# Attention over edges: other lags between the steps of a supertile, messages and maxima three supertiles at a time, unchecked column loads, index loads issued at another place

### Which function is being tuned?

```python
q = (x @ Wq).reshape(N, 4, 8); k = ...; v = ...
scores = jnp.einsum('ehd,ehd->eh', q[dst], k[src]) * inv_sqrt_d
m = jax.ops.segment_max(scores, dst, num_segments=N)
e = jnp.exp(scores - m[dst])
denom = jax.ops.segment_sum(e, dst, num_segments=N)
msg = jax.ops.segment_sum(e[:, :, None] * v[src], dst, num_segments=N)
attn_out = msg / jnp.maximum(denom, 1e-16)[:, :, None]
```

### Which lines change?

Five parts, all in the attention: (1) the lags and the order of the steps inside a slot are others on VectorE, ScalarE and TensorE; (2) `at_message`, `at_shift` and `at_prob` treat three supertiles in one instruction, and the gather of a slot group then waits once for all three; (3) the column load of VectorE has no bounds check, and loads ten columns at the head of a turn; (4) SyncE issues a group's index load three slots earlier in its order; (5) the semaphore counts follow. The diff is whole.

```diff
--- before.py
+++ after.py
@@ -433,6 +433,15 @@
                     column[0:1, bass.ds(at_first, n)], engines=[mybir.EngineType.DVE], min_val=0, max_val=largest)
                 return [None] * skip + list(found)
 
+            def state_columns(here, before):
+
+                at_first, n = (before[1] * UA, UA + 1) if before else (here[1] * UA, 1)
+                _, found = nc.values_load_multi_w_load_instructions(
+                    off_state[0:1, bass.ds(at_first, n)], engines=[mybir.EngineType.DVE], min_val=0, max_val=NA - 2,
+                    skip_runtime_bounds_check_because="open_at clamps the nodes to NP before it divides them by 64")
+                found = list(found)
+                return (found[0:UA], found[1:UA + 1]) if before else ([None] * UA, [None] * (UA - 1) + found)
+
             def add_window(p, k, source, credit, bank, itg, it, u, column=None):
                 g = number(itg, u)
                 window = acc[0:k, bass.ds(window_column(it, u) if column is None else column, W)]
@@ -586,7 +595,7 @@
                 dve.wait_ge(at["kv_stored"][s], 16 * len(range(s, NQ, 4)))
             dve.wait_ge(at["q_stored"], 32)
             do(V.memset(starts[:, :, ST:ST + 1], -BIG))
-            for name, r in (("expanded", C), ("score_step", 2 * C), ("scanned", 2 * C), ("diffed", 1), ("msg_ready", UA),
+            for name, r in (("expanded", C), ("score_step", 2 * C), ("scanned", 2 * C), ("diffed", 1), ("msg_ready", UA // C),
                             ("merge_step", 4), ("merged", C)):
                 dve.sem_inc(at[name], r)
             other = flat(Q)[:, 0:S * T].rearrange("p (s t) -> p s t", s=S)
@@ -659,19 +668,16 @@
                 dve.wait_ge(at["backed"], n + 1)
                 dve.wait_ge(at["scattered"], C * (n + 1))
                 got = psum[:, 4, 0:T * HB].rearrange("p (t k) -> p t k", t=T)
-                for i in range(C):
-                    V.tensor_tensor(at_msg[:, u + i, :, ATS:ATS + HEADS], got[:, :, i * HEADS:(i + 1) * HEADS],
-                                    first[:, bass.ds(it * UA + u + i, 1), :].rearrange("p a t -> p (a t)").unsqueeze(2)
-                                    .to_broadcast([P, T, HEADS]), ALU.mult)
+                V.tensor_tensor(at_msg[:, u:u + C, :, ATS:ATS + HEADS], got.rearrange("p t (i h) -> p i t h", i=C),
+                                first[:, bass.ds(it * UA + u, C), :].unsqueeze(3).to_broadcast([P, C, T, HEADS]), ALU.mult)
                 V.tensor_tensor(diff[:, :, :], score[:, b, :, :], got, ALU.subtract).then_inc(at["diffed"], 1)
 
             def at_message(itg, it, u):
-                g = number(itg, u, UA)
                 dve.wait_ge(at["probed"], chunk(itg, u, UA) + 1)
-                heads = at_msg[:, u, :, 0:ATS].rearrange("p t (h d) -> p t h d", h=HEADS)
+                heads = at_msg[:, u:u + C, :, 0:ATS].rearrange("p u t (h d) -> p (u t) h d", h=HEADS)
                 V.tensor_tensor(heads[:, :, :, 0:DH],
-                                at_rows[:, u, :, QC:KV].rearrange("p t (h d) -> p t h d", h=HEADS),
-                                heads[:, :, :, DH:DH + 1].to_broadcast([P, T, HEADS, DH]),
+                                at_rows[:, u:u + C, :, QC:KV].rearrange("p u t (h d) -> p (u t) h d", h=HEADS),
+                                heads[:, :, :, DH:DH + 1].to_broadcast([P, C * T, HEADS, DH]),
                                 ALU.mult).then_inc(at["msg_ready"], 1)
 
             def at_merge_peaks(itg, it, u, a):
@@ -702,27 +708,28 @@
                 V.tensor_tensor(running, term(0), term(1), ALU.add).then_inc(at["merged"], 1)
 
             def at_turn(here, before):
-                columns = lagging_columns(here, before, off_state, 7, UA, NA - 2)
+                sums_at, peaks_at = state_columns(here, before)
                 for u in range(UA):
-                    now, last, third, fourth, fifth, seventh = (back(here, before, u, k, UA) for k in (0, 1, 3, 4, 5, 7))
-                    if seventh:
-                        at_merge_peaks(*seventh, columns[u])
+                    now, second, fifth, sixth, seventh, eighth, ninth = (
+                        back(here, before, u, k, UA) for k in (0, 2, 5, 6, 7, 8, 9))
+                    if ninth:
+                        at_merge_sums(*ninth, sums_at[u])
+                    if second:
+                        at_products(*second)
+                    if u % C == 1 and seventh:
+                        at_message(*seventh)
                     if now:
                         at_expand(*now)
-                    if last:
-                        at_products(*last)
+                    if second:
+                        at_score(*second)
                     if u % C == 2 and fifth:
-                        at_shift(*fifth)
-                    if last:
-                        at_score(*last)
-                    if u % C == 1 and fourth:
-                        at_scan(*fourth)
-                    if seventh:
-                        at_merge_sums(*seventh, columns[u])
-                    if u % C == 1 and fourth:
-                        at_scan_back(*fourth)
-                    if fifth:
-                        at_message(*fifth)
+                        at_scan(*fifth)
+                    if eighth:
+                        at_merge_peaks(*eighth, peaks_at[u])
+                    if u % C == 0 and sixth:
+                        at_shift(*sixth)
+                    if u % C == 2 and fifth:
+                        at_scan_back(*fifth)
             sweeps(dve, n_at, at_turn, 0, open_at, NIA)
 
 
@@ -954,11 +961,18 @@
                 sp.wait_ge(at["window_step"], (w + 1) * ASTEPS)
                 sp.nop(nofuse=True)
 
-            def at_turn(here, before):
+            def at_turn(here, before, following=0):
                 for u in range(UA):
                     h = u // C
                     if u % C == 0:
-                        next_indices(at, here, before, h, UA)
+
+                        if h < 2:
+                            next_indices(at, here, before, h + 1, UA)
+                        elif here:
+                            for r in range(C):
+                                sp.wait_ge(at["gathered"][r], (here[0] + 1) * 16 * T)
+                            sp.nop(nofuse=True)
+                            load_idx(at, 0, following, UA)
                     if a := back(here, before, u, 0, UA):
                         g, s = number(a[0], u, UA), a[1] * UA + u
                         if u % C == 0:
@@ -975,7 +989,13 @@
                         sp.nop(nofuse=True)
                         row = sp.value_load(off_row[0:1, bass.ds(s, 1)], min_val=0, max_val=NP)
                         sp.dma_start(qwin[:, u % C, :], tab_q[bass.ds(row, WA), :]).then_inc(at["window_loaded"][u % C], 16)
-            sweeps(sp, n_at, at_turn, 0, at_begin, NIA)
+            with sp.Fori(0, n_at) as sweep:
+                at_begin(sweep)
+                at_turn((sweep * NIA, 0), None, 1)
+                with sp.Fori(1, NIA - 1) as it:
+                    at_turn((sweep * NIA + it, it), (sweep * NIA + it - 1, it - 1), it + 1)
+                at_turn((sweep * NIA + NIA - 1, NIA - 1), (sweep * NIA + NIA - 2, NIA - 2), 0)
+                at_turn(None, (sweep * NIA + NIA - 1, NIA - 1))
 
             last_indices(at, n_at * NIA, UA)
             first_indices(cv)
@@ -1014,15 +1034,16 @@
             pool.wait_ge(node.sem, marks["n_sweeps"])
             n_sweeps = pool.value_load(n_sweeps_i[0:1, 0:1], min_val=1, max_val=NP // W)
 
-            def gather(p, source, width, into, slot_free, done=0, ring=U, n=NI, sweeps_of=n_sweeps):
+            def gather(p, source, width, into, slot_free, done=0, ring=U, n=NI, sweeps_of=n_sweeps, free_at_once=1):
                 with pool.Fori(0, sweeps_of) as sweep:
                     w = sweep + done * sweeps_of if done else sweep
                     with pool.Fori(0, n) as it:
                         for u in range(ring):
                             if u % C == 0:
                                 pool.wait_ge(p["idx_loaded"][u // C], (w * n + it + 1) * 16)
-                            pool.wait_ge(p[slot_free], number(w * n + it, u, ring) + 1)
-                            pool.nop(nofuse=True)
+                            if u % free_at_once == 0:
+                                pool.wait_ge(p[slot_free], (chunk if free_at_once == C else number)(w * n + it, u, ring) + 1)
+                                pool.nop(nofuse=True)
                             for j in range(T):
                                 pool.indirect_dma_start(
                                     into[:, u, j, 0:width], None, source[:, :],
@@ -1038,7 +1059,7 @@
             n_at = pool.value_load(n_at_i[0:1, 0:1], min_val=1, max_val=NB * ST)
             for s in range(4):
                 pool.wait_ge(at["kv_stored"][s], 16 * len(range(s, NQ, 4)))
-            gather(at, tab_kv, KV, at_rows, "msg_ready", 0, UA, NIA, n_at)
```

(49 more changed lines are left out.)

### Where does the old version spend its time?

One profiled execution on the slowest core, in us unless ns is written; L12 is line 12 of the kernel. 1 busy time (PEld: TensorE's weight loads), 2 busy tenths in 40 slices (PEclk: granted clock), 3 DMA queues, 4 the chain that ended last, 5 costly groups with the idle time before them and its releaser, 6 DMA issues.

```text
span 13523.5 us, 219508 instructions
## 1 busy us (share of the span) xinstructions
PE 7706.8 (57%) x36858; PEld 5690.1 (42%) x36858; DVE 5139.7 (38%) x13938; ACT 5429.8 (40%) x19055; POOL 9188.7 (68%) x9404
## 2 busy tenths in 40 slices
PE   4666666666666666668999998344444442222225
PEld 2333334333334333337888887333333341111114
DVE  2111111111111111113333333555555558888885
ACT  3333333333333333332333332455555534444442
POOL 6777776777776777775777773666666637777663
PEclk9999999999999999999999999999999985555555
DMA  2222222333332222221111111333333324444442
GB/s 58 53 53 53 53 52 48 54 54 53 53 53 48 53 53 53 53 52 18 16 16 16 16 16 27 93 88 87 87 88 88 87 53 109 106 107 107 105 107 58
DMA packets 1580345, 825.74 MB, mean 61 GB/s; under 512 B 1037408, under 2 KB 1483974, under 8 KB 1579269
## 3 DMA queue, kind: packets, MB, share of 16 engines
q1 hardware_dynamic: 1279621, 593.61, 17.6%
q0 software_dynamic: 300672, 231.52, 10.2%
HBM read 598.58 MB, written 225.35 MB: 61 GB/s over the span
## 4 chain that ended last, share of the span: by engine, by line
POOL 28%; issue 24%; DVE 17%; PE 13%; DMA 7%; DVEq 5%; ACT 3%; POOLq 1%; ACTq 0%; SPq 0%
POOL rows L1027 28%; DVE msg L809 4%; DVE arena L801 4%; PE psum L1258 4%; DMA rows<-tab,idx 3%; DVEq L432 3%; DMA rows<-tab_tp,idx 2%; PE psum L1279 2%; PE psum L1249 2%; PE psum L1233 2%; ACT dist L1064 1%; PE psum L1371 1%; DMA idx<-in_src 1%; DVE arena L632 1%; DVE arena L647 1%
## 5 line engine op out<-in xcount | busy, mean ns | idle before, releaser
L1027 POOL DMA_INDIRECT rows<-tab,idx x4698 | 4438.3, 945 | 1608.7 <-issue 1545.0
L1064 ACT ACTIVATE dist<-iota,rel 128x64 f32<-128x64 f32 (+1 forms) x9396 | 2644.6, 344 | 404.8 <-DVE off L414 236.0
L1279 PE MATMUL psum<-onehot,rows 128*33 128x64 f32 x9396 | 1325.0, 312 | 2301.5 <-DMA rows<-tab,idx 1326.9
L1027 POOL DMA_INDIRECT arena<-tab_kv,idx x1566 | 1555.0, 993 | 1154.5 <-issue 395.3
L1279 PEld LDWEIGHTS psum<-onehot,rows 128*33 128x33 f32 x9396 | 959.5, 167 | 3172.6 <-issue 3106.4
L1027 POOL DMA_INDIRECT rows<-tab_cv,idx x1566 | 1548.0, 989 | 811.9 <-issue 375.1
L1027 POOL DMA_INDIRECT rows<-tab_tp,idx x1566 | 1643.2, 1049 | 575.8 <-issue 431.2
L441 DVE TENSOR_TENSOR acc<-acc,psum 33x64 f32 (+2 forms) x2610 | 557.0, 213 | 3705.6 <-PE psum L1279 3685.8
L1069 ACT ACTIVATE onehot<-dist,one 128x192 f32<-128x192 f32 (+1 forms) x3132 | 1507.2, 481 | 747.7 <-PE psum L1427 437.6
L1321 PE MATMUL psum<-onehot,arena 128*96 128x64 f32 x9396 | 1640.6, 371 | 148.0 <-DVE arena L532 146.3
L1321 PEld LDWEIGHTS psum<-onehot,arena 128*96 128x96 f32 x9396 | 1542.9, 278 | 249.5 <-issue 136.0
(11 more groups left out here) (193 smaller groups left out, 7382.8 us busy)
## 6 DMA issues: line engine op xcount, KB each, us to landing
tab_w<-arena SPq DMA_DIRECT2D x522, 384.0 KB
arena<-tab_w SPq DMA_DIRECT2D x522, 384.0 KB, 3.2
arena<-tab_dst SPq DMA_DIRECT2D x522, 192.0 KB
rows<-tab,idx POOLq DMA_INDIRECT x4698
arena<-in_feat SPq DMA_DIRECT2D x522, 48.0 KB
rows<-tab_tp,idx POOLq DMA_INDIRECT x1566, 2.4
arena<-tab_kv,idx POOLq DMA_INDIRECT x1566, 2.9
rows<-tab_cv,idx POOLq DMA_INDIRECT x1566
```

The lines of the kernel that those rows point to most:

```text
L1027: pool.indirect_dma_start(into[:, u, j, 0:width], None, source[:, :], bass.IndirectOffsetOnAxis(ap=idx[:, u, j:j + 1], axis=0)).then_inc(p ...
L1064: ins = A.activation(dist[:, j * width:(j + 1) * width], iota[:, 0:width], ACT.Square, bias=rel[:, bass.ds(it * ring + u, 1), j])
L1279: ins = M.matmul(psum[0:D + 1, u % 2, 0:W], rows[:, u, j, 0:D + 1], onehot[:, u, j, :], start=(j == 0), stop=(j == T - 1))
```

### How long did it take before?

| | us |
|---|---|
| median of three runs (lowest, highest) | 13454.6 (13435.03, 13466.95) |
| the profiled execution | 13525.3 |
| its span | 13523.5 |
| attention's gathers, first to last issue | 8469.2 to 10995.4 |

### What was expected?

VectorE was taken to bound the attention: 6.4 + 0.6 - 3.6 + 2.5 + 1.2 = 7.1 us a turn, to 36.7, taken as 37.0; 394 us less over 58 turns, 15 given back: 13,075 us, between 12,960 and 13,180.

### What happened to the run time?

The kernel now needs 3.2% less time.

The changed kernel takes 13,017.6 us (median of four runs, 13,001.8 to 13,030.0) against 13,455.2 us (four runs of the kernel before, 13,435.0 to 13,467.0): a ratio of 0.9676, 95% interval 0.9659 to 0.9692, or 437 us less. All of it is in the attention. Its gathers now run from 8392.6 to 10482.9 us, 2090.3 us where they took 2526.2: 436 us less. (The profiled execution of before, 13,525.3 us, lies 70 us above its median, and its attention began 77 us later; the difference of the medians is the attention's alone.)

The account below looks back on a forecast made before the run.

Parts of the forecast that it names:

- VectorE's order sets the attention's turn: Attention: engines' steps follow VectorE's order, so its standstills of 6.4, 6.3 and 4.9 us a turn are on the path.
- the lags and the order: Attention's slots: by the prediction's terms the lags give 6.4 + 0.6 - 3.6 = 3.4 us a turn.
- That new wait: ScalarE's scales stand behind the probabilities, which wait for the shift: about 1.2 us, three times a turn, 3.6 us.
- The whole wait for the exponentials: VectorE at the merge: 5.7 of the old 6.3 us a turn stay, and a new wait adds 3.6.
- Handling three supertiles in one instruction: Attention: messages and maxima made by three save about 1.2 us a turn.
- the end of the flags' wait: VectorE: scatter and flag come a full slot ahead of the maxima needing them, so 6.4 us a turn go.
- The column load: VectorE: nine checks of 0.28 us go, the load of up to 2.07 us stays: 2.5 us a turn less.
- the gathers' index waits: GpSimd's gathers: their index waits leave with the earlier index loads.
- The gathers as the next limit: GpSimd: 27 gathers of 1.24 us make 33.5 us a turn, just below the forecast 36.7.
- rubbing: Attention's turn: gathers just below the limit rub a little, so 37.0 us is taken instead of 36.7.
- the longer pipeline's ends: Attention's pipeline: 15 us of the gain given back for its longer ends.
- The way to slower that was named: Gathers freed by three start in bursts: 14.8 us for three supertiles instead of 14.6, ending at 13,490 us; slower 0.04.

### Why was the prediction right, and where a step of it was not?

**What bounded the kernel.** The prediction said that VectorE's order sets the attention's turn (nine supertiles of 384 edges), so that its standstill for other engines and at the load of its column registers is on the path. That held. Putting the bounds checks of that load back cost 2.9 us a turn and lengthened VectorE's standstill by the same 2.9 us, 170 us in the whole kernel. Taking other standstill away, by making the merge's scales (the exponentials that the merge of the sums waits for) ahead of ScalarE's other work, brought 114 us more. The Trainium skill's page "PSUM — Partial Sum Buffer", section "Engine vs sequencer instructions", says that the queues of ScalarE and VectorE are strictly first in, first out; the runs agree, since moving the scales up in ScalarE's order alone cut VectorE's wait for them from 8.8 to 3.3 us a turn.

**The main cause.** The change is 437 us faster because VectorE stands still less. A turn fell from 43.8 to 36.2 us, 7.6 less; of these, 7.1 are the three waits of VectorE (17.7 to 10.6 us: for the absent flags, for the merge's exponentials, at the column load), and 0.6 its busy time, with fewer instructions. The largest single part is the lags and the order: alone they brought 180 us, 3.3 us of 43.8 a turn (predicted 3.4). They end the 6.4 us in which VectorE waited for the absent flags, by which the merge leaves out nodes that a supertile does not hold, and give 3.8 us of them back to the merge's exponentials (6.3 to 10.1 us), because ScalarE now makes the probabilities ahead of the scales. That new wait had been forecast, at 1.2 us in one slot of three; in a slot of the changed kernel's timeline it measured 1.03 us. The whole wait for the exponentials is 8.8 us a turn there, where 9.3 were forecast. The removed checks are the second part: ten of them cost 170 us when put back. Handling three supertiles in one instruction is the third: 91 us.

**A reason that was inexact.** The prediction put the end of the flags' wait down to the scatter and the flag being a full slot ahead of the maxima. In slots nothing changed there: scatter, flag and maxima had the lags 6, 7, 7 and have 7, 8, 8. What changed is the order inside the slots. Before, the maxima stood at the head of VectorE's slot, while on ScalarE the flag stood behind the one-hot masks of the slot before. The flag's line of the kernel before, 9000 to 10500 us, has no idle time ahead of it (the last figure):

```profile
L1157 ACT ACTIVATE absent<-psum 128x1 f32<-128x1 f32 x308 | 46.5, 151 | 0.0
```

So the flag was late because ScalarE was busy, not because of the scatter. Now the masks come right behind the flag, and the maxima come behind the score, some 1.7 to 2.7 us into VectorE's slot. That the wait went with lags and order together is measured (6.4 to 0.0 us a turn with the lags and the order alone); that it is the order is read from the diff, and no run parted the two.

**Sizes a little off.** The column load was to give 2.5 us a turn, for nine checks, and gave 3.2 (4.9 to 1.7). The term left out that the new order hides a part of the load itself. Before, the load began 0.25 us after VectorE's last instruction of the turn; now it begins 0.6 us before the end of the last scan. With the lags and the order alone the standstill there was 4.5 us, although ten values were loaded and checked in place of nine. The other 2.8 are the checks, which cost 2.9 us a turn when they alone were put back. The Trainium skill's page "Runtime: NRT & Kernel Launch", section "Instruction fetch mechanics", gives about 200 ns a register for the instruction TENSOR_LOAD, told of registers loaded from HBM. Here, where the columns lie in SBUF, the on-chip buffer, it took 0.23 us a register in three loads of four (2.29 us for ten), which is near, and 0.11 in every fourth (1.07 us). Handling three supertiles in one instruction was to give 1.2 us a turn and gave 1.5. With the probabilities alone put back one by one the turn grew by 0.6 us and the time by 48 of the 91 us, so a large part of this term lies on ScalarE, though the prediction had named messages and maxima only.

**The step that failed outright.** The prediction said that the gathers' index waits (6.1 us a turn on GpSimd) would leave with the earlier index loads. They left without them: with the loads back at their old place GpSimd waited once, 0.3 us, and the time did not differ (0.9679 of the time before, against 0.9676). With the message made at its new lag, and three slots released at once, a slot of the ring becomes free only after its indices are there, so the place of the load no longer matters; which of the two does it, no run parts. The forecast needed these waits to end, since with them the gathers would have taken 39.6 us a turn (33.5 and 6.1); that they ended for another reason is luck. The earlier load is worth nothing that these runs can measure.

**The gathers as the next limit.** They were put at 33.5 us a turn, just below the forecast 36.7, with 0.3 us of rubbing and 15 us for the longer pipeline's ends. The limit is there: with the scales first the turn fell to 33.9 us, and VectorE waited for gathers, 3.1 us a turn, which it did not in the same stretch of any other kernel. The rubbing and the ends were not worked out from any row, and they did not show: the turn is 36.2 us, half a microsecond under the sum, and from the last gather to the last merge the kernel takes 29.5 us where it took 36.9. Half a microsecond in 58 turns (29 us) and the two allowances (17 and 15 us) make 61 us; the forecast of 13,075 us was 57 us above the measured 13,018.

**The way to slower that was named** was that gathers freed by three would start in bursts, with a hand-over in series each time. It did not show. GpSimd waits 95.9 us for messages in 41.4 turns, 2.3 us a turn, against 4.2 before (143.9 us in 34.2), and VectorE waited for a gather only twice in the whole attention of the changed kernel, 0.7 us in all. Three gathered supertiles lie ready by the time they are needed, since the products come four slots after the release.

### What carries over to other kernels?

In a pipeline of in-order engines, look at the engine with the most standstill between its own instructions, and ask of each wait what stands ahead of the awaited instruction in the other engine's order: another order and other lags ended a wait of 6.4 us a turn (3.8 of them came back as another wait), and moving three small ScalarE operations ahead of two hand-overs ended 5.5 more, of which the turn gained 2.3, as the gathers then set it. A bounds check on a register load is paid in series: 0.28 us for each value, 2.9 us of a 39 us turn. Before moving a transfer earlier because its consumer waits for it, see whether the consumer would still wait for it once the other parts of the change are made.

### What did the runs show of the hardware that was not expected?

VectorE's spread (a comparison of 128x384 values into bf16) is longer while GpSimd gathers. In the changed kernel's 1500 us the 42 spreads that begin between two gathers took 411 to 415 ns, and the 325 that begin within one and end before the next 409 to 574, 512 in the mean. GpSimd's gathers take 0.94 us as a rule. In the kernel before, 163 took 1.1 to 1.4 us, all of them beside a scan of VectorE's, though 111 others beside a scan were not longer. With the scales first 51 were long, up to 1.55 us, and 45 of them began within a spread. How the two fall together seems to decide who pays: with the change the spread takes 500 ns in the mean and a gather 944, with messages, maxima and probabilities one by one 432 and 991, and with the scales first both are near their least, 447 and 954. The Trainium skill's page "SBUF — State Buffer", section "SBUF: two separate sides", says that the two engines share a pair of ports under an exclusive lock, which a VectorE operation takes in a two-port mode or, against a GpSimd operation that reads SBUF, with two SBUF inputs, and that whichever starts first holds it. The numbers would fit, but no run here isolated it.

The record of TensorE's clock differed between executions of one kernel without its time differing. The kernel with the index loads moved back took 13,056, 13,062 and 13,079 us with a mean granted clock of 0.91 and 13,059 us with 0.50. The profiled stretch from 9000 to 10500 us shows 1.00 (2.4 GHz) in the changed kernel and 0.50 (1.2 GHz) in that one, while the attention's gathers took 2090.3 and 2089.7 us from first to last. The scatter's matmuls took 408 ns in both, but the ends of matmuls are modelled in these records, so only the times of the whole are firm.
